# Three expert accumulators for the whole phase, in place of four and then three

### What is the reference?

```python
h = jnp.einsum('ech,efh->ecf', buf, expert_w1)
x1, x2 = jnp.split(h, 2, axis=-1)
out = jnp.einsum('ecf,ehf->ech', x1 * jax.nn.silu(x2), expert_w2)
y = out[se, jnp.clip(rank, 0, CAPACITY - 1)]
y = jnp.where(valid[:, None], y * sw[:, None].astype(y.dtype), 0.0)
combined = jnp.zeros((T, H), x.dtype).at[st].add(y)
return (shared_out + combined).reshape(B, S, H)
```

### Which lines change?

Expert e now adds into accumulator e modulo 3 in every quad, so the row offsets repeat every three quads, and the waits that stood only in the last quad stand in all 16. Accumulator 3, its early read, its add on DVE and its share of the zero fill are gone; the DRAM tensor shrinks (its rows are rounded up to a multiple of 256 for the fill).

```diff
-QUADS, CHUNKS, ACCS = EXPERTS // 4, 5, 4
+QUADS, CHUNKS, ACCS = EXPERTS // 4, 5, 3
...
-    c[:, C_OFF:C_OFF + CHUNKS] = owner * SECOND
-    for n, accs in enumerate(((0, 1, 2, 0), (1, 2, 0, 1))):
-        c[:, C_OFF + (n + 1) * CHUNKS:C_OFF + (n + 2) * CHUNKS] = np.take(accs, owner) * SECOND
+    for n in range(ACCS):
+        c[:, C_OFF + n * CHUNKS:C_OFF + (n + 1) * CHUNKS] = (4 * n + owner) % ACCS * SECOND
...
-            for c in (3, 4):
-                sp.wait_ge(e_add[c], 16 * (QUADS - 2))
-            for j in range(PARTS):
-                load_part(3, j, f_early)
             for c in range(CHUNKS):
                 sp.wait_ge(e_add[c], 16 * QUADS)
             for j in range(PARTS):
-                for acc in range(3):
+                for acc in range(ACCS):
                     load_part(acc, j, f_late)
...
-            for q in range(QUADS - 2):
-                add(q, 0, (0, q), (1, q))
-                add(q, 1, (2, q))
-                add(q, 2, (3, q))
-                add(q, 3, (4, q))
+            for q in range(QUADS):
+                add(q, 0, (1, q), (2, q))
+                add(q, 1, (2, q), (3, q))
+                add(q, 2, (3, q), (4, q))
+                add(q, 3, (0, q + 1), (1, q + 1))
                 add(q, 4)
-
-            q = QUADS - 2
-            add(q, 0, (0, q), (1, q))
-            add(q, 1, (2, q))
-            add(q, 2, (3, q))
-            add(q, 3, (0, q + 1), (1, q + 1))
-            add(q, 4)
-
-            q = QUADS - 1
-            add(q, 0, (1, q), (2, q))
-            add(q, 1, (2, q), (3, q))
-            add(q, 2, (3, q), (4, q))
-            add(q, 3, (0, q + 1), (1, q + 1))
-            add(q, 4)
...
-                                      offs[:, max(0, q - QUADS + 3), :], ALU.add)
+                                      offs[:, q % ACCS, :], ALU.add)
...
-                dve.wait_ge(f_late[j], 48)
+                dve.wait_ge(f_late[j], 16 * ACCS)
                 dve.tensor_tensor(part(0, j), part(0, j), part(1, j), ALU.add).then_inc(f_pair, 1)
-                dve.wait_ge(f_early[j], 16)
-                dve.tensor_tensor(part(2, j), part(2, j), part(3, j), ALU.add).then_inc(f_pair, 1)
-                dve.wait_ge(f_pair, 2 * j + 2)
+                dve.wait_ge(f_pair, j + 1)
                 dve.tensor_tensor(part(0, j), part(0, j), part(2, j), ALU.add).then_inc(f_sum, 1)
```

More of the change, by code:

```diff
@@ L55 @@
 EW = 2 * FFN + FCH * DIM
-QUADS, CHUNKS, ACCS = EXPERTS // 4, 5, 4
+QUADS, CHUNKS, ACCS = EXPERTS // 4, 5, 3
 WRING, QRING, YRING = 6, 2, 3
 SECOND = TOKENS + SPARE
+OUT = ACCS * SECOND + (-(ACCS * SECOND - TOKENS)) % (2 * P)
 PART, PARTS = 4 * DIM, 8
@@ L65 @@
 C_OFF = C_SIN + 2 * SEQ
-C_OWN = C_OFF + 3 * CHUNKS
+C_OWN = C_OFF + ACCS * CHUNKS
 C_END = C_OWN + CHUNKS * 4
@@ L188, in decoder_layer @@
         stb = sb("stb", [P, 4, 6])
-        zero = sb("zero", [P, 404])
+        zero = sb("zero", [P, 272])
         mvb = sb("mvb", [P, LATES, 2])
@@ L238, in decoder_layer @@
         er = sb("er", [P, QRING, CHUNKS, ROW])
-        offs = sb("offs", [P, 3, CHUNKS], I32)
+        offs = sb("offs", [P, ACCS, CHUNKS], I32)
         tok4 = sb("tok4", [P, YRING, CHUNKS], I32)
@@ L250, in decoder_layer @@
         Vf = V[:, :, :, :].rearrange("p a b c -> p (a b c)")
-        places = [(x3T, 8), (pe2f, 6), (pTf, 6), (KTf, 6), (Vf, 6)]
+        places = [(x3T, 8), (pe2f, 6), (pTf, 6), (KTf, 4)]
         parts = [(home, n) for home, count in places for n in range(count)]
@@ L360, in decoder_layer @@
         s_off = sem("s_off")
-        f_early = [sem(f"f_early{j}") for j in range(PARTS)]
         f_late = [sem(f"f_late{j}") for j in range(PARTS)]
@@ L417, in _ @@
                              blank[:, h, :].unsqueeze(1).to_broadcast([HALF, EXPERTS, ROW])).then_inc(s_fill, 16)
-            flat = out[TOKENS:ACCS * SECOND, :].rearrange("(a b) c -> a (b c)", a=P).rearrange("a (n w) -> a n w", w=404)
+            flat = out[TOKENS:OUT, :].rearrange("(a b) c -> a (b c)", a=P).rearrange("a (n w) -> a n w", w=272)
             for b in range(2, BATCHES):
@@ L422, in _ @@
                     sp.wait_ge(s_zero, 1)
-                    sp.dma_start(flat, zero[:, :].unsqueeze(1).to_broadcast([P, 32, 404])).then_inc(s_acc, 16)
+                    sp.dma_start(flat, zero[:, :].unsqueeze(1).to_broadcast([P, 32, 272])).then_inc(s_acc, 16)
             def load_expert(e):
@@ L1449 @@
     args = [nc.dram_tensor(n, a.shape, mybir.dt.from_np(a.dtype), kind="ExternalInput").ap() for n, a in arrays.items()]
-    out = nc.dram_tensor("out", [ACCS * SECOND, DIM], F32, kind="ExternalOutput").ap()
+    out = nc.dram_tensor("out", [OUT, DIM], F32, kind="ExternalOutput").ap()
     decoder_layer(nc, *args, out)
```

### What did one profiled run look like?

One profiled execution on the slowest core, in us unless ns is written; L12 is line 12 of the kernel. 1 busy time (PEld: TensorE's weight loads), 2 busy tenths in 40 slices (PEclk: granted clock), 3 DMA queues, 4 the chain that ended last, 5 costly groups with the idle time before them and its releaser, 6 DMA issues.

```text
span 643.1 us, 12034 instructions
## 1 busy us (share of the span) xinstructions
PE 571.2 (89%) x3796; PEld 484.3 (75%) x3796; DVE 402.7 (63%) x1733; ACT 301.2 (47%) x810; POOL 407.6 (63%) x392
## 2 busy tenths in 40 slices
PE   4997999999997877999999799999999999999700
PEld 3885788788787774788788546679999999999700
DVE  3796688888886896688888653334344444444317
ACT  2654566666664553566666332214444444444300
POOL 3762137777777777747777777723767676777620
PEclk9999999999998997999999999999999999999955
DMA  8999146666554930244445001137999999999769
GB/s 245 306 211 184 58 129 189 191 191 190 161 155 141 320 103 7 59 120 118 118 117 215 0 18 35 33 101 219 273 304 284 299 295 296 296 290 292 177 173 362
DMA packets 99893, 116.99 MB, mean 182 GB/s; under 512 B 14225, under 2 KB 82130, under 8 KB 99832
## 3 DMA queue, kind: packets, MB, share of 16 engines
q1 hardware_dynamic: 76024, 102.98, 52.1%
q0 software_dynamic: 23808, 13.26, 12.4%
HBM read 84.25 MB, written 49.26 MB: 208 GB/s over the span
## 4 chain that ended last, share of the span: by engine, by line
PE 66%; POOL 11%; DVE 10%; issue 5%; DMA 4%; ACT 3%; SPq 0%; POOLq 0%; DVEq 0%
PE ps L816 16%; PE ps L685 13%; PE ps L711 12%; POOL slots L543 10%; PE ps L826 8%; PE ps L705 6%; PE ps L609 2%; PE ps L806 1%; PE ps L834 1%; DVE rsn L1017 1%; DMA out<-yr,tok 1%; PE ps L635 1%; DMA bo_all<-bo 1%; DVE x3T L1356 1%; DMA pT<-out 1%
## 5 line engine op out<-in xcount | busy, mean ns | idle before, releaser
L543 POOL DMA_INDIRECT slots<-rows,idx x256 | 251.0, 980 | 104.7 <-issue 76.2
L557 POOL DMA_INDIRECT out<-yr,tok x80 | 123.9, 1548 | 68.0 <-issue 33.6
L816 PE MATMUL ps<-xeT,EWT 128*128 128x160 f32 x768 | 115.0, 299 | 0.4 <-ACT xeT L975 0.4
L816 PEld LDWEIGHTS ps<-xeT,EWT 128*128 128x128 f32 x768 | 106.3, 190 | 0.6 <-ACT xeT L975 0.6
L685 PE MATMUL ps<-KT,q2T 128*128 128x512 f32 (+1 forms) x256 | 104.5, 532 | 0.0
L711 PE MATMUL ps<-V,pT 128*128 128x128 f32 (+1 forms) x832 | 99.1, 276 | 0.0
L711 PEld LDWEIGHTS ps<-V,pT 128*128 128x128 f32 (+1 forms) x832 | 96.4, 193 | 0.0
L1323 DVE TENSOR_TENSOR g<-sil,ps 128x480 f32<-128x480 f32 x64 | 41.9, 654 | 77.6 <-PE ps L816 60.3
L936 ACT ACTIVATE pT<-ps 128x512 f32<-128x512 f32 (+1 forms) x128 | 58.9, 515 | 25.0 <-PE ps L705 25.0
L685 PEld LDWEIGHTS ps<-KT,q2T 128*128 128x128 f32 x256 | 45.0, 195 | 32.9 <-issue 32.8
L954 ACT ACTIVATE pe<-ps,nmx 128x1024 f32<-128x1024 f32 x64 | 59.1, 928 | 15.3 <-DVE nmx L1241 14.7
(11 more groups left out here) (156 smaller groups left out, 914.2 us busy)
## 6 DMA issues: line engine op xcount, KB each, us to landing
EWT<-ew SPq DMA_DIRECT2D x64, 576.0 KB, 5.0
KT<-ctxT SPq DMA_DIRECT2D x16, 800.5 KB, 5.2
V<-ctxN SPq DMA_DIRECT2D x16, 768.0 KB
slots<-blank SPq DMA_DIRECT2D x2, 3860.0 KB, 33.9
er<-slots SPq DMA_DIRECT2D x16, 482.5 KB, 5.6
out<-zero SPq DMA_DIRECT2D x1, 6464.0 KB
slots<-rows,idx POOLq DMA_INDIRECT x256, 2.1
out<-pe SPq DMA_DIRECT2D x8, 256.0 KB, 2.2
```

Of the source, the lines that this page charges most:

```text
L543: pool.indirect_dma_start(slots, bass.IndirectOffsetOnAxis(ap=idx[:, r, k:k + 1], axis=0), rows[:, r, :], None, bounds_check=last_slot, oo ...
L557: pool.indirect_dma_start(out, bass.IndirectOffsetOnAxis(ap=tok4[:, q % YRING, c:c + 1], axis=0), yr[:, q % YRING, c, :], None, bounds_che ...
L816: last = mm(ps[:, bank + p, j * CAP:(j + 1) * CAP], EWT[:, e % WRING, f0 + j * P:f0 + (j + 1) * P], xeT[:, (e // 4) % 2, at:at + CAP], sta ...
```

### What were the times without the change?

| What | Value |
|---|---|
| median of 3 runs | 643.18 us (642.64 to 645.92) |
| the profiled execution | 644.98 us |
| its span | 643.1 us |
| PE busy | 571.2 us (89%) |
| DVE busy | 402.7 us (63%) |
| POOL busy | 407.6 us (63%) |
| the 80 accumulating adds (L557): POOL busy, mean of one | 123.9 us, 1548 ns |
| idle of POOL ahead of them | 68.0 us |
| first and last start of an add | 441.1 and 614.4 us |

### What was expected?

POOL's chain of adds, a loop of two landings per quad, was to become the bound of the expert phase over TensorE. Sum: 643.2 + 24 for 14 longer quads - 1 for removed work = 666 us, range 650 to 682 us.

### Did it help?

Slower: a run takes 2.9% more time than it did.

The kernel after the change takes 662.3 us in the median (660.17 to 667.37, 4 runs) beside 644.4 us of the kernel before on the same chip (642.64 to 645.92, 4 runs). The ratio is 1.029 with a 95% interval of 1.026 to 1.032: it is slower by 2.9%.

The account below looks back on a forecast made before the run.

Parts of the forecast that it names:

- TensorE bounds the expert phase, the adds only follow it: Expert phase before the change: TensorE is never idle, the adds follow without a queue, and a quad takes 10.9 us.
- A loop through the landings becomes the bound: POOL's adds in the expert phase: two landings of 6.0 us per quad plus POOL's waking, about 12.6 us against TensorE's 10.9.
- The lag is never hidden from the end: End of the expert phase: the adds' lag, growing by 1 to 2.5 us per quad, shows in full in the kernel's time.
- 14 x 1.7 = 24 us: Loss over the 14 quads to which the loop is new, at about 12.6 us each.
- Three buffers of rows hide the lag from TensorE at first: Expert phase: three buffers of rows at first keep TensorE from feeling the adds' lag of 1 to 2.5 us per quad.
- The removed work is worth about 1 us: Early read, some zero fill under attention and one of three VectorE adds per part in the tail: 1 us gained.
- The way to the other side: Expert phase: fewer adds in flight land in 5 us or less, the loop fits in 10.9 us, 641.5 us; faster 0.06.

### Why was the prediction right, and where two of its steps missed?

I forecast 666 us with a range of 650 to 682, and slower with a chance of 0.88. Measured were 662.3 us, against 644.4 before.

Some words for what follows: a quad is four experts, whose rows are added to the tokens in five chunks, 0 to 4. POOL issues one accumulating DMA per chunk, in order, 1.85 us from one to the next. A landing is the time from the start of POOL's instruction until its semaphore tells that the data has arrived in DRAM.

The main cause is the wait of chunk 3 for the landing of chunk 1 of its own quad, which the change puts into all quads. With all the new waits alone the kernel before goes from 644.5 to 665.4 us. With this wait alone it took 653.6 and 661.8 us, and a quad of adds 12.3 us in place of 10.9; with all the others but this one it took 645.6 us, which is no loss. So the loss is not in the accumulators' number but mainly in one wait on POOL. How the last microseconds divide between this wait alone and all of them together stays open, as the one wait alone has only these two times.

**TensorE bounds the expert phase, the adds only follow it.** Right: TensorE was busy all the time from 448 to 596 us, and a quad of adds took 10.9 us there. With a quarter of the weight traffic the kernel before still took 644.2 us.

**A loop through the landings becomes the bound.** Right in the outcome and in its size, 12.6 us a quad forecast and 12.57 measured up to quad 13. It is only half right in how the loop closes. I had two landings per quad in it, chunk 1 to chunk 3 and chunk 3 to the next chunk 1, as if both were needed, and left out that POOL issues in order: while it waits ahead of chunk 3 it can't issue anything else, and after that it has three issues of 1.85 us to the next chunk 1. In the kernel after, the first half ended with chunk 1's landing in each of 13 quads and the second with chunk 3's in 5 of them; the halves take 6.2 and 6.3 us in the mean of quads 1 to 12. But the second landing isn't needed for the loss: with chunk 3's wait alone the way back is three issues every time, and a quad still takes 12.27 us. The place in the kernel before from which I had read the loop shows this too: the chunk 1 at 608.37 us, which I took for the end of a second landing, had an idle time of 0.30 us before it, as after any issue. A quad of POOL is 5 x 1.85 = 9.25 us plus what isn't covered of an awaited landing.

- Chunk 1 to chunk 3 is two issues, 3.7 us. A landing of 6 us plus 0.7 us from landing to start leaves 3.0 us bare: an estimate of 12.3 us a quad, over TensorE's 10.9. Measured with this wait alone: 12.27, with landings of 5.8 us in the mean and 0.9 us from landing to start.
- Chunk 2 to the next chunk 0, and the other waits on the quad before, have three issues or 5.56 us. They leave 1.2 us bare: an estimate of 10.4 us, inside the 10.9. Measured with these alone: 11.03, beside 10.90 without them, and 645.6 us in all.
- With the landings at 3.3 us the first wait leaves 0.3 us: an estimate of 9.6 us a quad. Measured in the kernel after, once the weight loads had ended: 9.57 and 9.74.

**The lag is never hidden from the end.** This step failed in part, and the price of 14 x 1.7 = 24 us was too high by it: the trace shows 17.5. The quads lost 21.3 us up to quad 13. But then the weight loads end, landings fall to 3.3 us, and a quad of adds takes 9.6 us where TensorE made one in 10.9, so the adds catch up some 2.5 us in two quads. Another 1.3 us come off because the kernel before had this wait in its quad 14 already. A lag is paid at the end only as far as the queue can't run faster once the load has gone.

**Three buffers of rows hide the lag from TensorE at first.** Right: from 520 us on VectorE waits for a free buffer (23.8 us in 7 waits), and TensorE's busy time falls to 37.4 us of 40. The adds didn't suffer from it: after 520 us one of them waited for a result of VectorE, for 1.05 us, and the next one then waited for a landing.

**The removed work is worth about 1 us.** Near it. Without the waits, what the change removes brings 2 us (642.0 against 644.5, with the fourth accumulator left out of the sum). VectorE's work in the tail fell from 15.5 to 11.1 us, but the tail's length is the same, 28.9 against 28.7 us from the last add's start, and the final loads and stores hold the DMA engines at 328 GB/s on average as they did at 331. What the early read of the fourth accumulator cost the kernel before isn't separated from the wait beside it: together they made one quad 12.2 us long. With the new waits in the kernel before, that read slid behind TensorE's end, and chunk 1 to chunk 3 took 8.6 us beside it, where the kernel after has 4.2.

**The way to the other side was that landings get shorter with fewer adds in flight.** They did get shorter, by too little: chunk 1 landed in 5.4 us in the mean where it had taken 6.8, and 5.4 us, 0.8 us to chunk 3's start and three issues make an estimate of 11.8 us, still over TensorE's 10.9. Less traffic beside the adds does it. With a quarter of the weight loads and all of the change's waits the landings took 3.8 us, and the kernel 641.5 us. That I had named 641.5 us for the case of short landings is luck: my own sum, 643.2 less 1 us for the removed work, gives 642.2.

### What carries over to other kernels?

A wait at an in-order queue's head costs what is left of the latency after the work that stands between the two in that queue, and it is paid on every turn as far as it exceeds the room that the queue has. So count the issues between an operation and the one that waits for it: here two issues of 1.85 us were too few for a landing of 6 us, and three were enough, as the phase left POOL 10.9 - 9.25 = 1.65 us a quad. Before saving a buffer that keeps such operations apart, take their latency under the load that runs beside them, and ask whether the saved work was on the path: here it was worth 2 us, and all the waits together cost 21.

### What did the runs show of the hardware?

The same accumulating DMA of 128 rows of 512 bytes lands in 3.3 us (median) when nothing else moves, 3.8 us (median) beside a quarter of the weights (126 to 132 GB/s in all), and 6.3 us beside all of them (293 GB/s in all), with 9.4 us as the longest seen in a trace of this study. Its size is the same in all three, and in the last two so are the matmuls beside it. A plain indirect DMA of 128 rows of 772 bytes landed in 2.1 us (median) in the kernel before, so the accumulating one took longer with fewer bytes; what of that is the accumulating isn't separated. The Trainium skill, "DMA: Bandwidth & Descriptors", section "Queues, rings and completion order", says that each DMA engine goes round the queues that have work, one packet at a time; by that rule an add's packets wait behind those of the weights. The landings of 3.8 and 6.3 us agree with it, but they don't tell a wait in the queues from one in the memory. The same page, section "Anatomy of one DMA — SWDGE (gpsimd) path", fits a DMA's time as 2.0 us plus the bytes at 436 GB/s. For 64 KB that is an estimate of 2.15 us; the traces show 3.2 us at least, counted from the start of POOL's instruction, and double that under load, so here the measurement decides.

POOL's own price of such a DMA is steady: 1.55 us of work and 0.30 us to the next, 1.85 us from one add to the next where it waits for nothing, in every trace.
